# Four units' statistics move to ScalarE, and three sums go ahead of a reciprocal

## The chip, the cores and the metric

The kernel runs on all 8 cores of one Trainium2 chip, one sample of the batch on each core. A core has TensorE (PE, matmuls into PSUM), VectorE (DVE), ScalarE (ACT), GpSimd (POOL) and SyncE (SP, which here only starts transfers), and 16 DMA engines. The metric is the device time in microseconds of the slowest core. The parameters are copied to all cores; nothing is exchanged between them.

## What is computed

Per sample, x is 256 channels by 16384 tokens (128 x 128). Cut to what matters:

```python
g = _gn(x)                                        # GroupNorm: 32 groups of 8 channels, over all tokens
qkv = einsum('bchw,oc->bhwo', g, w_qkv) + b_qkv   # 16 heads, q, k, v of 16 each
k, v = _layernorm(k, kln_w, kln_b), _layernorm(v, vln_w, vln_b)   # over the 16 of a head, ddof=1
kv = einsum('bnhd,bnhe->bhde', k, v) / n          # 16 x 16 per head, a sum over all tokens
out = x + einsum('bnhd,bhde->bnhe', q, kv)
```

The mean and variance of GroupNorm need all tokens of a channel before the first token can be normalised. The sum over all tokens (kv) must be complete before the first token of the output can be made. So there are three stages with a barrier between each two.

## The kernel before, in words

The channels are two halves of 128 (one per partition), the tokens 32 units of 512, or 64 steps of 256.

Stage one (0 to about 66 us). SP loads x in transfers of two units (512 KB), first the 16 transfers of half 0, then those of half 1. VectorE takes mean and variance of each unit with one bn_stats (`unit_stats`, L745), and joins the 32 results of a half with bn_aggr (`channel_stats`, L749). TensorE then averages over the 8 channels of a group: `mean_over_group` (L1033) and `square_over_group` (L1037) are two tiny matmuls, with VectorE between them (`group_mean`) and ScalarE and VectorE behind them (`group_std`, `group_scale`). Ahead of this the weights are prepared: GpSimd scales them (L484), ScalarE rounds them to fp16 (`w_hi`, L592), GpSimd takes the remainder (`w_lo`, L488). When half 0 has its scale, ScalarE, GpSimd and VectorE normalise units of it and TensorE projects 16 "early" steps with half 0 alone, while VectorE goes on with the bn_stats of half 1 (the "window", about 41 to 64 us).

Stage two (66 to about 238 us). For each step TensorE projects k and v, VectorE adds the bias into a ring of eight slots (`add_bias`, L839), ScalarE squares (`squares`, L654), VectorE sums the squares (`sum_squares`, L845), ScalarE takes roots (L660), GpSimd adds epsilon and multiplies the two sigmas (`sigmas`, L507 and L511), VectorE inverts (`invert`, L852, for two steps at once), GpSimd scales v (`scale_v`, L519), and TensorE adds the step to kv (`accumulate`, L1107). The last two steps, 62 and 63, are finished by VectorE alone: `last_scales` (L944, L946, L947) and three `scale_last` (L951). Step 63 is handled in two tiles. `read_sums` (L859) then takes the sums out, and a short chain of small matmuls and VectorE operations gives the matrix of stage three.

Stage three (about 242 to 327 us). `mix` multiplies this matrix with all tokens, ScalarE scales the result out of PSUM, and SP stores it.

The order of work on each engine is the order of the code. Nothing is scheduled by a table around the change. `unread` issues matmuls whose result nobody reads, to fill TensorE's idle time. They stand in TensorE's queue like any other: what is behind them waits for them. Ahead of the first group of them stand waits for `w_hi` and `w_lo` (`setup_hi`, `setup_lo`). The numbers of fillers at the end of stage two are in the loop over `zip(range(STEPS - LAG + 1, STEPS), ...)`, one number for each of the steps 58 to 63.

Of the kernel before, what the change touches and what calls it, by code (L numbers as in the profile page):

```python
# [20 lines left out]
P = 128  # L21
# [6 lines left out]
KV = 2 * HEADS * J  # L28
# [4 lines left out]
UNIT = 2 * STEP  # L33
UNITS = N // UNIT
STEPS = N // STEP
# [7 lines left out]
LAG = 7  # L43
# [29 lines left out]
RELOADED = 22  # L73
KEPT = UNITS - RELOADED
AHEAD = 1

Y_SCALE = 64.0
W_SCALE = 1024.0
# [8 lines left out]
fp32 = mybir.dt.float32  # L87
# [36 lines left out]
def build(nc, x, w_qkv, k_rows, vln_w, vln_b, consts, out):  # L124
# [5 lines left out]
    with ctx:  # L130
        def sb(name, shape, dt):
            return ctx.enter_context(nc.sbuf_tensor(name, shape, dt))

        def sem(name):
            return ctx.enter_context(nc.semaphore(name))
# [20 lines left out]
        l_sc = sb("l_sc", [P, 2, PACK], fp32)  # L156
        stats = sb("stats", [P, HALVES, UNITS, 6], fp32)
        chan = sb("chan", [P, HALVES, 2], fp32)
        dev = sb("dev", [P, HALVES], fp32)
        dev2 = sb("dev2", [P, HALVES], fp32)  # L160
        gn_eps = sb("gn_eps", [P, 1], fp32)
# [122 lines left out]
        x_again = {u: sem(f"x_again{u}") for u in range(KEPT, UNITS, 2)}  # L284
        stored = [sem(f"stored{i}") for i in range(OUTS)]
        stats_done = sem("stats_done")
        chan_ready = sem("chan_ready")
        dev_ready = sem("dev_ready")
        group_sum = sem("group_sum")
# [52 lines left out]
        def first_place(u, a):  # L342

            if (u, a) == (0, 1):
                return first_x
            if a == 1 and u >= KEPT:
                return passing[:, (u - KEPT) % PASSING, :]
            return place(u, a)
# [42 lines left out]
        @block.sync  # L391
        def _(sp):
            with nc.allow_non_contiguous_dma(reason="small parameters"):
                sp.dma_start(wt[:, 0:PAIRS // 2, 0:C], weights[:, 0:PAIRS // 2, :]).then_inc(weights_in, 16)
                sp.dma_start(tab2, consts[0:PAIR, C_KEPT:C_QL]).then_inc(pair_tables_in, 16)

            for (u, units, a), loaded in x_in.items():
                to = first_place(u, a)
                if units == 2 and a == 1 and u >= KEPT:
                    i = (u - KEPT) % PASSING  # L400
                    to = passing[:, i:i + 2, :]
                elif units == 2:
                    to = xw[:, u + a * UNITS:u + a * UNITS + 2, :]
                if a == 1 and u >= KEPT + PASSING:
                    sp.wait_ge(stats_done, UNITS + u - PASSING + units)
                tokens = x_v[:, a, u * UNIT:(u + units) * UNIT]
                if units == 2:
                    tokens = tokens.rearrange("p (i t) -> p i t", t=UNIT)
                sp.dma_start(to, tokens).then_inc(loaded, 16)  # L409

            for u, loaded in x_again.items():
                last = ((u - KEPT + 2) * UNIT - 1) // (GT * KV)
                sp.wait_ge(biased, EARLY_AT[last] + 1)
                to = early[:, (u - KEPT) * UNIT:(u - KEPT + 2) * UNIT]
                sp.dma_start(to, x_v[:, 1, u * UNIT:(u + 2) * UNIT]).then_inc(loaded, 16)

            for k in range(STEPS):
                u, half = k // 2, k % 2
                for i, tok in enumerate(out_parts(k)):
                    sp.wait_ge(evacuated, k + 1 + i)  # L420
                    sp.dma_start(out_v[:, half, u * UNIT:(u + 1) * UNIT][:, tok], o_sb[:, k % OUTS, tok])\
                      .then_inc(stored[k % OUTS], 16)
            for i in range(OUTS):
                sp.wait_ge(stored[i], 16 * sum(len(out_parts(k)) for k in range(i, STEPS, OUTS)))

        @block.gpsimd
        def _(pool):
# [9 lines left out]
            def keep_diagonal(t, size, above):  # L437

                blocks = t.rearrange("p (k c) -> p k c", c=size)
                nc.gpsimd.affine_select(blocks, blocks, [[-size, P // size], [0, size]], ALU.is_ge, 0.0, base=0,  # L440
                                        channel_multiplier=1).then_inc(blocks_above, 1)
                pool.wait_ge(blocks_above, above)
                nc.gpsimd.affine_select(blocks, blocks, [[size, P // size], [0, size]], ALU.is_ge, 0.0, base=size - 1,
                                        channel_multiplier=-1).then_inc(blocks_made, 1)
# [7 lines left out]
                                    channel_multiplier=-1).then_inc(blocks_made, 1)  # L452
            keep_diagonal(avg, GROUP, 1)
            keep_diagonal(mask, D, 2)

            pool.wait_ge(setup_kl, 3)
            pool.wait_ge(pair_tables_in, 16)
# [101 lines left out]
        def _(act):  # L559
# [27 lines left out]
            nc.scalar.activation(g_mat[:, 1, :], blend[:, 1, 0:C + 1], ACT.Copy).then_inc(act_setup, 1)  # L587
            act.wait_ge(setup_norms, 1)
            nc.scalar.activation(norms_kept, norms_spread, ACT.Copy).then_inc(setup_norms_kept, 1)
            act.wait_ge(setup_ws, 3)  # L590
            for a in range(HALVES):
                nc.scalar.activation(w_hi[:, a, :], ws[:, a, :], ACT.Copy).then_inc(setup_hi, 1)  # L592
# [138 lines left out]
        def _(dve):  # L731
# [7 lines left out]

            def unit_stats(a, units):  # L740
                for u in units:
                    load = next(c for c in x_in if c[2] == a and c[0] <= u < c[0] + c[1])
                    if u == load[0]:
                        dve.wait_ge(x_in[load], 16)
                    dve.bn_stats(stats[:, a, u, :], first_place(u, a)).then_inc(stats_done, 1)  # L745

            def channel_stats(a):
                dve.wait_ge(stats_done, UNITS * (a + 1))
                dve.bn_aggr(chan[:, a, :], stats[:, a, :, :]).then_inc(chan_ready, 1)  # L749

            def group_mean(a):
# [91 lines left out]
            def sum_squares(s, tiles=ALL):  # L843
                dve.wait_ge(squared, s + 1 + tiles.start)
                dve.tensor_reduce(sigma[:, s % SIGS, tiles, :],  # L845
                                  squares_at(s).rearrange("p (t h j) -> p t h j", t=GT, j=J)[:, tiles, :, :],
                                  AX.X, ALU.add).then_inc(summed, 1)

            def invert(b):
                dve.wait_ge(sig_kv_ready, b + 1)  # L850
                both = sig_kv[:, 2 * b % SIGS:2 * b % SIGS + 2, :, :]
                dve.reciprocal(both, both).then_inc(inv_ready, 1)  # L852
# [119 lines left out]
                if w in CHORE_AT:  # L972
                    chore(CHORE_AT.index(w) + 3)

            invert(STEPS // 2 - 2)
            sum_squares(STEPS - 2)
            for tiles in LAST_TILES:
                sum_squares(STEPS - 1, tiles)
            last_scales()
            scale_last(STEPS - 2)  # L980
            for tiles in LAST_TILES:
# [7 lines left out]
        def _(pe):  # L989
# [174 lines left out]
            def unread(count, into=blend[:, 0, 0:KV]):  # L1164

                for _ in range(count):
                    pe.matmul(into, w_hi[:, 0, 0:P], w_hi[:, 1, :], start=True, stop=True)

            for left, count in ((15, 3), (12, 4), (9, 4), (6, 2)):
                pe.wait_ge(stats_done, UNITS - left)
                unread(count)
            mean_over_group(0)
            unread(3)
# [10 lines left out]
            for s in range(STEPS):  # L1186
# [8 lines left out]
                if s >= LAG and s % 2 == 1:  # L1195
                    accumulate(s - LAG)
                    accumulate(s - LAG + 1)
            for s, waiting in zip(range(STEPS - LAG + 1, STEPS), (0, 11, 2, 6, 0, 0)):
                accumulate(s)
                unread(waiting, small[:, 0:KV])  # L1200
            multiply_t()
# [61 lines left out]
```

## Time and profile before

| | |
|---|---|
| time, median of 3 runs | 328.35 us (328.07 to 328.59) |
| profiled execution, its own time | 328.76 us |
| span of its slowest core (core 4) | 327.0 us |
| spans of the eight cores | 324.9 to 327.0 us |
| PE, ACT, DVE, POOL busy | 93%, 68%, 65%, 56% of the span |
| chain that ended last, by engine | PE 39%, POOL 26%, DVE 16%, DMA 9% |

The profile is one execution; a row of its timeline gives the start in microseconds from the first instruction, the duration, the engine, the line of the code, and in brackets how long the engine was idle before it and what released it. The time of an execution is its span and some 1.8 us around it. Rows are of core 4 where nothing else is said.

### The profile page before, as it was taken

How to read it: one execution, taken by the hardware profiler on the slowest of the kernel's cores; microseconds unless marked ns; L12 is line 12 of the kernel's file. 1: busy time of each engine (PE TensorE's matmuls, PEld its weight loads, DVE VectorE, ACT ScalarE, POOL GpSimd, SP SyncE). 2: the span in 40 equal slices, each digit the busy share in tenths (PEclk: the TensorE clock that was granted, in tenths of full speed). 3: DMA queues.
4: the chain of work that ended last, by engine and by line, in shares of the span. 5: the costliest groups of instructions: out<-in, count | busy, mean ns of one | idle time of the engine just before them, and what ended most of it. 6: DMA issues, size and time to landing. Idle time of an engine off the chain costs nothing.

```text
span 327.0 us, 8107 instructions; the slowest of 8 cores (324.9 to 327.0 us)
## 1 busy us (share of the span) xinstructions
PE 303.0 (93%) x3412; PEld 154.7 (47%) x3412; DVE 212.1 (65%) x284; ACT 220.9 (68%) x328; POOL 183.8 (56%) x222
## 2 busy tenths in 40 slices
PE   7841899799999999999999999999899999999996
PEld 6620344344555555555554455555454444444443
DVE  0599799859999998999999999989730000000000
ACT  1212198789979789698986988965426556656655
POOL 4217188539999989999897998996500000000000
PEclk9755799999999999999999999999999999999999
DMA  6999999200201222012220220000005555555555
GB/s 158 289 322 329 323 326 330 87 2 0 66 11 57 68 64 68 9 61 66 66 66 4 66 66 3 4 3 2 2 34 207 211 194 201 213 199 198 211 204 192
DMA packets 17149, 40.73 MB, mean 125 GB/s; under 512 B 2256, under 2 KB 3288, under 8 KB 17112
## 3 DMA queue, kind: packets, MB, share of 16 engines
q1 hardware_dynamic: 16352, 39.77, 36.2%
q8 instruction: 27, 0.44, 0.6%
q10 hardware_dynamic: 760, 0.44, 0.6%
q14 instruction: 10, 0.08, 0.1%
HBM read 23.42 MB, written 16.78 MB: 123 GB/s over the span
## 4 chain that ended last, share of the span: by engine, by line
PE 39%; POOL 26%; DVE 16%; DMA 9%; SPq 4%; issue 3%; ACT 2%; DVEq 0%; ACTq 0%
POOL kv L519 10%; POOL xw L500 8%; DMA xw<-in_x 6%; PE prod L1129 5%; PE prod L1125 5%; PE prod L1124 5%; DVE sigma L845 4%; DVE stats L745 4%; SPq L409 4%; POOL early L500 3%; PE blend L1124 3%; PE blend L1129 3%; PE blend L1125 3%; DMA kv<-in_x 3%; PE prod L1043 3%
## 5 line engine op out<-in xcount | busy, mean ns | idle before, releaser
L654 ACT ACTIVATE sq<-kv 128x960 f32<-128x960 f32 (+1 forms) x65 | 64.0, 986 | 21.9 <-DVE kv L839 21.4
L845 DVE TENSOR_REDUCE sigma<-sq 128x64 f32<-128x960 f32 (+1 forms) x65 | 73.0, 1125 | 0.0
L519 POOL TENSOR_TENSOR kv<-kv,sig_kv 128x512 f32<-128x512 f32 x62 | 65.6, 1060 | 8.4 <-DVE sig_kv L852 8.4
L500 POOL TENSOR_TENSOR xw<-ys,xw 128x512 f16<-128x512 f32 (+1 forms) x41 | 47.1, 1149 | 18.9 <-ACT xw L624 11.1
L676 ACT ACTIVATE kv<-prod,shift,out_scale 128x512 f32<-128x512 f32 (+1 forms) x42 | 32.3, 772 | 21.3 <-PE prod L1129 21.3
L1043 PE MATMUL prod<-w_hi,xw 128*128 128x480 f16 x112 | 41.2, 367 | 0.8 <-POOL early L500 0.8
L1044 PE MATMUL prod<-w_lo,xw 128*128 128x480 f16 x112 | 41.0, 366 | 0.0
L1045 PE MATMUL prod<-w_hi,xw 128*128 128x480 f16 x112 | 41.0, 366 | 0.0
L839 DVE TENSOR_TENSOR kv<-prod,bias 128x960 f32<-128x960 f32 x31 | 35.1, 1131 | 0.5 <-PE prod L1045 0.4
L745 DVE BATCH_NORM_STATS2 stats<-xw 128x6 f32<-128x512 f32 x41 | 25.6, 681 | 11.5 <-DMA xw<-in_x 11.4
L618 ACT ACTIVATE ys<-xw,y_shift,y_scale 128x512 f32<-128x512 f32 x38 | 30.3, 801 | 0.0
L676 ACT ACTIVATE kv<-blend,shift,out_scale 128x512 f32<-128x512 f32 x22 | 17.1, 777 | 18.6 <-PE blend L1129 18.6
L1107 PEld LDWEIGHTS acc<-kv 128*32 128x32 f32 x2048 | 21.1, 110 | 14.8 <-issue 11.5
L1107 PE MATMUL acc<-kv 128*32 128x32 f32 x2048 | 25.0, 199 | 1.5 <-POOL kv L519 1.0
L500 POOL TENSOR_TENSOR early<-ys,early 128x512 f16<-128x512 f32 x22 | 25.6, 1164 | 0.0
L624 ACT ACTIVATE xw<-ys 128x512 f16<-128x512 f32 x40 | 24.6, 618 | 0.2
L1043 PE MATMUL prod<-w_hi,early 128*128 128x480 f16 x60 | 22.0, 367 | 0.0
L1045 PE MATMUL prod<-w_hi,early 128*128 128x480 f16 x60 | 22.0, 366 | 0.0
L1044 PE MATMUL prod<-w_lo,early 128*128 128x480 f16 x60 | 22.0, 366 | 0.0
L852 DVE RECIPROCAL sig_kv<-sig_kv 128x64 f32<-128x64 f32 x31 | 17.0, 549 | 7.4 <-POOL sig_kv L511 7.3
L1043 PE MATMUL blend<-w_hi,xw 128*128 128x480 f16 x56 | 20.6, 367 | 0.0
L1044 PE MATMUL blend<-w_lo,xw 128*128 128x480 f16 x56 | 20.5, 366 | 0.0
(206 smaller groups left out, 570.7 us busy)
## 6 DMA issues: line engine op xcount, KB each, us to landing
out<-kv SPq DMA_DIRECT2D x63, 256.0 KB, 2.1
xw<-in_x SPq DMA_DIRECT2D x20, 512.0 KB, 17.4
early<-in_x SPq DMA_DIRECT2D x11, 512.0 KB, 3.7
kv<-in_x SPq DMA_DIRECT2D x10, 512.0 KB, 19.4
kv<-in_x SPq DMA_DIRECT2D x3, 256.0 KB, 8.8
early<-in_w_qkv ACTq DMA_DIRECT2D x1, 384.0 KB, 7.6
early<-in_w_qkv SPq DMA_DIRECT2D x1, 384.0 KB, 7.0
xw<-in_x SPq DMA_DIRECT2D x1, 256.0 KB, 21.4
```

Of the source, the lines that this page charges most:

```text
L500: nc.gpsimd.tensor_tensor(y_lo(u, a)[:, tok], ys[:, q % YS, tok], y_hi(u, a)[:, tok], ALU.subtract).then_inc(split_ready, 1)
L519: nc.gpsimd.tensor_tensor(v, v, sig_kv[:, s % SIGS, :, :, None].to_broadcast([P, GT, HEADS, D]), ALU.mult).then_inc(v_scaled, 1)
L618: nc.scalar.activation(ys[:, q % YS, :], place(u, a), ACT.Identity, scale=y_scale[:, a:a + 1], bias=y_shift[:, a:a + 1]).then_inc(normed, 1)
L654: nc.scalar.activation(squares_at(s).rearrange("p (t h j) -> p t h j", t=GT, j=J)[:, tiles, :, :], kv[:, s % KVS, tiles, :, 0:J], ACT.Squa ...
L676: nc.scalar.activation(o_sb[:, k % OUTS, tok], (mix_bank(k), small)[i][:, tok], ACT.Identity, scale=out_scale[:, half:half + 1], bias=shif ...
L745: dve.bn_stats(stats[:, a, u, :], first_place(u, a)).then_inc(stats_done, 1)
L839: dve.tensor_tensor(kv[:, s % KVS, tiles, :, 0:J], sums_of(s)[:, tiles, :].rearrange("p t (h j) -> p t h j", j=J), other, ALU.add).then_in ...
L845: dve.tensor_reduce(sigma[:, s % SIGS, tiles, :], squares_at(s).rearrange("p (t h j) -> p t h j", t=GT, j=J)[:, tiles, :, :], AX.X, ALU.ad ...
L1043: pe.matmul(o, hi, w_hi[:, a, :], start=first, stop=False)
L1044: pe.matmul(o, hi, w_lo[:, a, :], start=False, stop=False)
L1045: return pe.matmul(o, lo, w_hi[:, a, :], start=False, stop=last)
L1107: ins = pe.matmul(acc[r:r + PACK, g * PACK:(g + 1) * PACK], kv[:, i, t, HEADS + h:HEADS + h + PACK // D, :], kv[:, i, t, h:h + PACK // D, ...
```

## The change

Two places are touched, and the fillers beside each.

1. Units 16, 17, 20 and 21 of half 0 get no bn_stats. ScalarE reads each of them twice: a Copy with an accumulator output gives the sum, a Square with minus the mean as bias and an accumulator output gives the sum of squared deviations. Small Copies write both into the fields of `stats` that bn_stats would have written (the element counts are set by GpSimd). All of it stands in ScalarE's code behind the copy of the norm rows and ahead of the rounding of `w_hi`.
2. At the end of stage two the last `invert`, for steps 60 and 61, goes behind the three `sum_squares` of steps 62 and 63.

The fillers now use `minus_scale` in the place of `w_hi`; in stage one there are 6 and 5 ahead of the mean instead of 3, 4, 4 and 2, and behind steps 59 and 61 there are 14 and 0 instead of 11 and 6.

```diff
+STATS_BY_SCALAR = (16, 20)
+STATS_HERE = UNITS - 2 * len(STATS_BY_SCALAR)
...
+            for u in STATS_BY_SCALAR:
+                nc.gpsimd.memset(stats[:, 0, u:u + 2, 0:6:3], UNIT / 2.0).then_inc(counts_set, 1)
...
+            for n, u in enumerate(STATS_BY_SCALAR):
+                act.wait_ge(x_in[(u, 2, 0)], 16)
+                for i in range(2):
+                    nc.scalar.activation(ys[:, i, :], first_place(u + i, 0), ACT.Copy,
+                                         accum_out=unit_sums[:, n, i:i + 1]).then_inc(unit_summed, 1)
+                act.wait_ge(unit_summed, 2 * n + 2)
+                nc.scalar.activation(minus_means[:, n, :], unit_sums[:, n, :], ACT.Copy,
+                                     scale=-1.0 / UNIT).then_inc(means_turned, 1)
+                act.wait_ge(means_turned, n + 1)
+                for i in range(2):
+                    nc.scalar.activation(ys[:, 2 + i, :], first_place(u + i, 0), ACT.Square, bias=minus_means[:, n, i:i + 1],
+                                         accum_out=about_means[:, n, i:i + 1]).then_inc(squared_about, 1)
...
             act.wait_ge(setup_ws, 3)
...
             def channel_stats(a):
-                dve.wait_ge(stats_done, UNITS * (a + 1))
+                dve.wait_ge(stats_done, STATS_HERE + UNITS * a)
+                if a == 0:
+                    dve.wait_ge(counts_set, len(STATS_BY_SCALAR))
+                    dve.wait_ge(stats_by_scalar, 2 * len(STATS_BY_SCALAR))
                 dve.bn_aggr(chan[:, a, :], stats[:, a, :, :]).then_inc(chan_ready, 1)
...
-            invert(STEPS // 2 - 2)
             sum_squares(STEPS - 2)
             for tiles in LAST_TILES:
                 sum_squares(STEPS - 1, tiles)
+            invert(STEPS // 2 - 2)
             last_scales()
...
-            for left, count in ((15, 3), (12, 4), (9, 4), (6, 2)):
-                pe.wait_ge(stats_done, UNITS - left)
+            for left, count in ((8, 6), (6, 5)):
+                pe.wait_ge(stats_done, STATS_HERE - left)
                 unread(count)
...
-            for s, waiting in zip(range(STEPS - LAG + 1, STEPS), (0, 11, 2, 6, 0, 0)):
+            for s, waiting in zip(range(STEPS - LAG + 1, STEPS), (0, 14, 2, 0, 0, 0)):
```

ScalarE's order in stage one, before, from the copy of the norm rows on:

```order
L589 ACTIVATE early<-prod 128x128 [waits setup_norms]
L592 ACTIVATE w_hi<-early 128x480 [waits setup_ws]
L592 ACTIVATE w_hi<-early 128x480
L593 ACTIVATE bias<-early 128x480
L594 ACTIVATE sq<-early 128x480
L605 ACTIVATE x_scale<-small,gn_eps 128x1 [waits group_sum]
```

And now, where the second of two equal groups (units 20 and 21) stands in full:

```order
L618 ACTIVATE stats<-unit_sums 128x4
L621 ACTIVATE stats<-about_means 128x4 [waits squared_about]
L608 ACTIVATE ys,unit_sums<-xw 128x512 [waits x_in_0_20]
L608 ACTIVATE ys,unit_sums<-xw 128x512
L611 ACTIVATE minus_means<-unit_sums 128x2 [waits unit_summed]
L615 ACTIVATE ys,about_means<-xw,minus_means 128x512 [waits means_turned]
L615 ACTIVATE ys,about_means<-xw,minus_means 128x512
L618 ACTIVATE stats<-unit_sums 128x4
L621 ACTIVATE stats<-about_means 128x4 [waits squared_about]
L626 ACTIVATE w_hi<-early 128x480 [waits setup_ws]
L626 ACTIVATE w_hi<-early 128x480
```

Two groups of seven instructions now stand ahead of the rounding of `w_hi`.

TensorE's order in the same stretch, before:

```order
L1167 MATMUL blend<-w_hi 128x480 [waits stats_done,setup_lo,setup_hi]
L1167 MATMUL blend<-w_hi 128x480 x2
L1167 MATMUL blend<-w_hi 128x480 [waits stats_done]
L1167 MATMUL blend<-w_hi 128x480 x3
L1167 MATMUL blend<-w_hi 128x480 [waits stats_done]
L1167 MATMUL blend<-w_hi 128x480 x3
L1167 MATMUL blend<-w_hi 128x480 [waits stats_done]
L1167 MATMUL blend<-w_hi 128x480
L1033 MATMUL small<-chan,tab 128x1 [waits chan_ready,blocks_made]
```

And now:

```order
L1206 MATMUL blend<-minus_scale 128x480 [waits stats_done,setup_lo,setup_hi]
L1206 MATMUL blend<-minus_scale 128x480 x5
L1206 MATMUL blend<-minus_scale 128x480 [waits stats_done]
L1206 MATMUL blend<-minus_scale 128x480 x4
L1072 MATMUL small<-chan,tab 128x1 [waits chan_ready,blocks_made]
L1206 MATMUL blend<-minus_scale 128x480 x3
```

Eleven fillers instead of thirteen stand ahead of the mean over the group, and the first still waits for `w_hi` and `w_lo`.

VectorE's order at the end of stage two, before, from the last `add_bias` on:

```order
L839 TENSOR_TENSOR kv<-prod,early 128x64x15 [waits early_kept,projected,kv_done]
L845 TENSOR_REDUCE sigma<-sq 128x64 [waits squared]
L852 RECIPROCAL sig_kv<-sig_kv 128x64 [waits sig_kv_ready]
L845 TENSOR_REDUCE sigma<-sq 128x64 [waits squared]
L845 TENSOR_REDUCE sigma<-sq 128x32 [waits squared] x2
L944 TENSOR_TENSOR kv<-sigma,eps_h 128x128 [waits sigma_ready]
L946 TENSOR_TENSOR sig_kv<-kv 128x64 [waits dve_step]
```

And now:

```order
L878 TENSOR_TENSOR kv<-prod,early 128x64x15 [waits early_kept,projected,kv_done]
L884 TENSOR_REDUCE sigma<-sq 128x64 [waits squared] x2
L884 TENSOR_REDUCE sigma<-sq 128x32 [waits squared] x2
L891 RECIPROCAL sig_kv<-sig_kv 128x64 [waits sig_kv_ready]
L983 TENSOR_TENSOR kv<-sigma,eps_h 128x128 [waits sigma_ready]
L985 TENSOR_TENSOR sig_kv<-kv 128x64 [waits dve_step]
```

The reciprocal for steps 60 and 61 now stands between the last sum and the first operation of `last_scales`.

## Rows read from the trace of the kernel before

**Rows 1.** Span and mean granted TensorE clock of two cores.
```profile
core 2: 326.8 us, clock 0.958
...
core 4: 327.0 us, clock 0.963
```

**Rows 2.** Chain that ended last, in order of time: start us, us, what.
```profile
15.27 19.70 DMA xw<-in_x
...
48.29 9.28 DMA kv<-in_x
```

**Rows 3.** Timeline of VectorE, core 4, stage one, bn_stats of half 0.
```profile
17.20 2.55 DVE L745 BATCH_NORM_STATS2 stats<-xw 128x6 f32<-128x512 f32 x4 [0.34 <-DMA xw<-in_x]
...
30.72 2.54 DVE L745 BATCH_NORM_STATS2 stats<-xw 128x6 f32<-128x512 f32 x4 [0.53 <-DMA xw<-in_x]
```

**Rows 4.** Timeline of VectorE, core 1, the same stretch.
```profile
27.30 9.59 DVE L745 BATCH_NORM_STATS2 stats<-xw 128x6 f32<-128x512 f32 x16
```

**Rows 5.** Timeline of ScalarE, core 4, stage one.
```profile
28.48 1.10 ACT L592 ACTIVATE w_hi<-early 128x480 f16<-128x480 f32 x2 [9.09 <-POOL early L484]
...
40.81 0.80 ACT L618 ACTIVATE ys<-xw,y_shift,y_scale 128x512 f32<-128x512 f32 x1
41.64 0.63 ACT L624 ACTIVATE xw<-ys 128x512 f16<-128x512 f32 x1
```

**Rows 6.** Timeline of TensorE, core 4, stage one.
```profile
31.41 5.32 PE L1167 MATMUL blend<-w_hi 128*128 128x480 f16 x13 [7.15 <-DVE stats L745]
37.48 0.35 PE L1033 MATMUL small<-chan,tab 128*128 128x1 f32 x2 [0.76 <-DVE chan L749]
```

**Rows 7.** Busy times in a stretch, core 4; then PEclk, DMA share, GB/s.
```profile
36.20:36.40 0.20, 0.20 (x2) 0.00 (x0) 0.17 (x2) 0.00 (x0) 0.00 (x0) 0.50 1.04 338
```

**Rows 8.** Timeline of VectorE, core 4, end of the window.
```profile
63.54 1.02 DVE L749 BATCH_NORM_AGGREGATE chan<-stats 128x2 f32<-128x192 f32 x1
```

**Rows 9.** Timeline of VectorE, core 2, start and end of the window.
```profile
38.52 0.16 DVE L754 COPY gmean<-small 128x1 f32<-128x1 f32 x1 [0.56 <-PE small L1033]
...
63.29 1.02 DVE L749 BATCH_NORM_AGGREGATE chan<-stats 128x2 f32<-128x192 f32 x1
```

**Rows 10.** Timeline of VectorE, core 4, end of stage two.
```profile
231.77 0.55 DVE L852 RECIPROCAL sig_kv<-sig_kv 128x64 f32<-128x64 f32 x1 [1.41 <-POOL sig_kv L511]
232.24 2.21 DVE L845 TENSOR_REDUCE sigma<-sq 128x64 f32<-128x960 f32 x3
234.74 0.38 DVE L944 TENSOR_TENSOR kv<-sigma,eps_h 128x128 f32<-128x128 f32 x1 [0.29 <-ACT sigma L665]
235.15 0.27 DVE L946 TENSOR_TENSOR sig_kv<-kv 128x64 f32<-128x64 f32 x1
...
236.05 1.36 DVE L951 TENSOR_TENSOR kv<-kv,sig_kv 128x512 f32<-128x512 f32 x3
237.87 0.42 DVE L859 TENSOR_TENSOR kv<-acc,tab 128x256 f32<-128x256 f32 x1 [0.46 <-PE acc L1107]
```

**Rows 11.** Timeline of ScalarE, core 4, end of stage two.
```profile
230.61 1.08 ACT L654 ACTIVATE sq<-kv 128x480 f32<-128x480 f32 x2
...
234.48 0.23 ACT L665 ACTIVATE sigma<-sigma 128x32 f32<-128x32 f32 x1 [0.33 <-DVE sigma L845]
```

**Rows 12.** Timeline of GpSimd, core 4, end of stage two.
```profile
232.40 2.07 POOL L519 TENSOR_TENSOR kv<-kv,sig_kv 128x512 f32<-128x512 f32 x2 [0.67 <-DVE sig_kv L852]
```

**Rows 13.** Timeline of TensorE, core 4, end of stage two.
```profile
234.53 0.46 PE L1107 MATMUL acc<-kv 128*32 128x32 f32 x32
```

**Rows 14.** Timeline of VectorE and GpSimd, core 4, middle of stage two.
```profile
174.09 1.59 DVE L803 TENSOR_SCALAR stats<-ident,d_row 128x128 f32<-128x128 f32 x2
174.53 1.06 POOL L519 TENSOR_TENSOR kv<-kv,sig_kv 128x512 f32<-128x512 f32 x1
...
184.54 1.15 POOL L500 TENSOR_TENSOR early<-ys,early 128x512 f16<-128x512 f32 x1
185.18 0.59 DVE L811 TENSOR_TENSOR l_sc<-l_mat,f_turned 128x64 f32<-128x64 f32 x1
```

More of the change, by code:

```diff
@@ L158, in build @@
         chan = sb("chan", [P, HALVES, 2], fp32)
+        unit_sums = sb("unit_sums", [P, len(STATS_BY_SCALAR), 2], fp32)
+        minus_means = sb("minus_means", [P, len(STATS_BY_SCALAR), 2], fp32)
+        about_means = sb("about_means", [P, len(STATS_BY_SCALAR), 2], fp32)
         dev = sb("dev", [P, HALVES], fp32)
@@ L286, in build @@
         stats_done = sem("stats_done")
+        counts_set = sem("counts_set")
+        unit_summed = sem("unit_summed")
+        means_turned = sem("means_turned")
+        squared_about = sem("squared_about")
+        stats_by_scalar = sem("stats_by_scalar")
         chan_ready = sem("chan_ready")
@@ L404, in _ @@
                 if a == 1 and u >= KEPT + PASSING:
-                    sp.wait_ge(stats_done, UNITS + u - PASSING + units)
+                    sp.wait_ge(stats_done, STATS_HERE + u - PASSING + units)
                 tokens = x_v[:, a, u * UNIT:(u + units) * UNIT]
@@ L589, in _ @@
             nc.scalar.activation(norms_kept, norms_spread, ACT.Copy).then_inc(setup_norms_kept, 1)
+            for n, u in enumerate(STATS_BY_SCALAR):
[10 more added lines that the diff above has]
+                                         accum_out=about_means[:, n, i:i + 1]).then_inc(squared_about, 1)
+                wide_sums, wide_squares = (t[:, n, :, None].to_broadcast([P, 2, 2]) for t in (unit_sums, about_means))
+                nc.scalar.activation(stats[:, 0, u:u + 2, 1:6:3], wide_sums, ACT.Copy,
+                                     scale=1.0 / UNIT).then_inc(stats_by_scalar, 1)
+                act.wait_ge(squared_about, 2 * n + 2)
+                nc.scalar.activation(stats[:, 0, u:u + 2, 2:6:3], wide_squares, ACT.Copy,
+                                     scale=0.5).then_inc(stats_by_scalar, 1)
             act.wait_ge(setup_ws, 3)
@@ L741, in unit_stats @@
                 for u in units:
+                    if a == 0 and u // 2 * 2 in STATS_BY_SCALAR:
+                        continue
                     load = next(c for c in x_in if c[2] == a and c[0] <= u < c[0] + c[1])
@@ L1166, in unread @@
                 for _ in range(count):
-                    pe.matmul(into, w_hi[:, 0, 0:P], w_hi[:, 1, :], start=True, stop=True)
-            for left, count in ((15, 3), (12, 4), (9, 4), (6, 2)):
-                pe.wait_ge(stats_done, UNITS - left)
+                    pe.matmul(into.rearrange("p (k c) -> p k c", c=KV // 4), minus_scale[:, :],
+                              minus_scale[:, None, 0:KV // 4].to_broadcast([P, 4, KV // 4]), start=True, stop=True)
+            for left, count in ((8, 6), (6, 5)):
+                pe.wait_ge(stats_done, STATS_HERE - left)
                 unread(count)
```

## The prediction, made before the changed kernel ran

> **What bounds the kernel now.** I read the spans of the cores first, then the chain of waits in order of time, then the timelines of the engines around the two places that the change touches, each on the slowest core and on one or two others.
>
> The spans say that no core stands far behind: core 4 ends last and core 2 is 0.2 us shorter [rows 1]. The change must help all of the late cores, or it helps none.
>
> Stage one is a race between loads and bn_stats. On core 4 the chain runs through a load that lands at 15.27 + 19.70 = 34.97 [rows 2], so the last two bn_stats of half 0 start when their data arrives, and two of them (half of 2.54 [rows 3]) and the aggregation stand behind it until TensorE's mean at 37.48 [rows 6]. VectorE also stood idle ahead of the transfers that begin at units 8 and 24, for 0.34 and 0.53 us [rows 3]. Core 1 is different: there 16 bn_stats run without a gap, 9.59 us from 27.30 to 36.89 [rows 4].
>
> The end of stage two is a relay. VectorE waits 1.41 us for GpSimd's product, inverts, and only then sums the squares of 62 and 63 [rows 10]. ScalarE's roots follow the sums, VectorE's own last scales follow the roots, TensorE's last accumulation follows them, and `read_sums` starts at 237.87. Nothing of stage three can start before, so a microsecond here is a microsecond of the span.
>
> **The four units in stage one.** Removed: four bn_stats at 2.54 / 4 = 0.64 us [rows 3], 2.5 us of VectorE. On core 4 this buys nothing: the last load lands when it lands, two bn_stats follow, and their four missing sisters only lengthen the idle time before. On core 1 up to some 0.7 us could come free, until the loads bind there too.
>
> Added on ScalarE, per group of two units: two Copies of 0.63, two Squares of at most 0.80 (the price of an Identity with two pointer operands [rows 5]), and three small ones at about 0.23 [rows 11]: 1.26 + 1.60 + 0.69 = 3.55 us. Neighbours overlap by about 0.1 each, which gives 3.0 at the least. What the accumulator output costs no row shows. I bound it by nothing and by another small instruction of 0.23 for each of the four, so a group takes 3.0 to 4.3 us; I take 3.5, near the plain sum of rows.
>
> When are they done? Loads of two units land 1.69 us apart: VectorE waited for the one of unit 8 until 17.20 and for the one of unit 24 until 30.72, eight loads later [rows 3]. So units 16 and 17 are there at 23.9, and 20 and 21 at 27.3. ScalarE is idle for 9.09 us up to 28.48 [rows 5]; the two groups end at 23.9 + 7.0 = 30.9. This is 2.4 us after `w_hi` begins now.
>
> Behind `w_hi` stands a queue. Now it goes from 28.48 to the first filler at 31.41 [rows 5, 6], 2.93 us by way of GpSimd's `w_lo`. Then the first filler starts at 30.9 + 2.9 = 33.8. A filler takes 5.32 / 13 = 0.41 us [rows 6] at the granted clock of 0.50, the lower level of 1.2 GHz, which core 4 still has at 36.2 [rows 7]. Eleven take 4.5 us, to 38.3. The mean over the group stands behind them, and is ready to start at 37.48. Up to 0.8 us late on core 4; less if the clock rises during the fillers.
>
> Does this reach the end? In the window core 4 takes 63.54 - 37.88 = 25.66 us from `group_mean` (0.40 behind the matmul at 37.48) to its second aggregation, core 2 only 63.29 - 38.52 = 24.77 [rows 8, 9]. The 0.89 more is waiting for loads of half 1. These sit in a full queue (issued at 48.29, landing 9.28 later [rows 2]) and don't come later when VectorE does. So core 4 absorbs 0.8. Core 2's matmul stands at 38.52 - 0.40 = 38.12 now, so fillers until 38.3 cost it 0.2. Stage one as a whole: core 4 0, core 2 +0.2 us.
>
> **The order at the end of stage two.** VectorE is free at 231.77 - 1.41 = 230.36 [rows 10]. The squares of 62 are done by then, those of 63 at 230.61 + 1.08 = 231.69 [rows 11], before the third sum wants them. So the sums run from 230.4 to 232.6 instead of to 234.45. The last root (0.23) ends at 232.87 instead of 234.71. The reciprocal now runs from 232.55 to 233.1; L944 follows at 233.0 instead of 234.74, 1.7 us earlier.
>
> The price: GpSimd's two `scale_v` of 60 and 61 waited for the reciprocal and start at 233.15 instead of 232.40, 2.07 us [rows 12], until 235.2. Before, they ended at 234.47, ahead of L944. Now they lie beside L944, L946 and L951, each of which reads two tensors from SBUF, as GpSimd's operations do.
>
> What that does can be seen in the middle of the stage [rows 14]. L811 is a product of 64 elements, like L946, which takes 0.27 alone [rows 10]. Beside GpSimd it took 0.59 and ended at 185.77, 0.08 us behind GpSimd's L500 (185.69). The two L803 behind 174.09 took 1.59 and ended 0.1 us behind the L519 that ended at 175.59: the second waited out a whole GpSimd operation. GpSimd lost nothing visible. So VectorE's operation waits for the end of the GpSimd operation that runs.
>
> Played through: L944 starts at 233.0, before GpSimd's 233.15, and takes the port until 233.38. The first L519 runs until 234.4. L946 waits and ends at 234.5. The reciprocal L947, with one input, ends at 235.1 (0.55, as L852). The second L519 runs until 235.45. L951 waits for it and takes 1.36: 236.8 instead of 237.41. The accumulations of 61 and 62 find their place before that. TensorE follows by the same 0.46, and `read_sums` starts at 237.2: -0.65 us.
>
> The Trainium skill, "SBUF — State Buffer", section "SBUF: two separate sides", says that VectorE and GpSimd share one port pair, that it is an exclusive lock held for the whole instruction, and that a VectorE operation with two SBUF inputs falls under it. By that rule the sum is the -0.65 just made, and without it the -1.35 of the first rival; this case's rows side with the rule.
>
> **The fillers.** Fourteen take as long as GpSimd's later start leaves idle, and the six taken away stood where TensorE now has accumulations. Their operands cost no columns more or less. I count 0; if TensorE's clock fell to its lower level here, the first matmuls of stage three would run at half rate, some tenths to a few microseconds.
>
> **The sum.** Core 4: 327.0 - 0.65 = 326.35. Core 2: 326.8 + 0.2 - 0.65 = 326.35. So -0.65 on the slowest, and about +0.1 for whichever core meets the worst clock: -0.55. Against the profiled execution (328.76 us: the span and 1.76 around it) this is 328.2; that execution lies 0.4 above the median of the runs, 328.35, so the forecast is 327.8.
>
> **Rivals.**
>
> *The port costs nothing there.* Then L944 to L951 keep their 2.67 us: L951 ends at 235.7. TensorE is next: step 61 can only be accumulated behind GpSimd's 235.2, then 62 and 63, at less than 0.46 each [rows 13], to 236.4. `read_sums` at 236.5, -1.35: 327.0 us. For it: the blocked rows are few. Against it: all of them end on GpSimd's boundary.
>
> *GpSimd gets the port first.* L944 leads by only 0.15 us. If it is late, it waits for the first L519 (to 234.2), L946 for the second (to 235.2), and L947 and L951 follow: 235.3 + 0.55 + 1.4 = 237.25. -0.15, with +0.1 of stage one: 328.3 us.
>
> *ScalarE is late and the fillers hold the mean (slower).* With 4.3 us for a group the two end at 32.5, the fillers run from 35.4 to 39.9. Core 2's mean is then 1.8 us late, core 4's 2.4, of which it absorbs 0.9. The three fillers that follow, at 0.41, hold the second tiny matmul for another 0.4. Core 2: 326.8 + 2.2 - 0.65 = 328.35, +1.35: 329.7 us. It decides from about 4.0 us for a group (+0.7 or more). For it: the accumulator's price is unknown and the fillers wait for `w_lo`. Against it: each of the four accumulators would have to cost a whole small instruction more, with no overlap anywhere.
>
> *All cores are bound by VectorE in stage one,* as core 1 is. Then 0.5 us comes free on top of the 0.65: 327.3 us. Against it: rows 2.
>
> **How the numbers follow.** A difference of 0.2%, 0.66 us, is about what a measurement of this kernel can tell from none; the bounds are 327.7 and 329.0. The forecast has 0.42, the free port 0.16, GpSimd first 0.17, late ScalarE 0.17, VectorE-bound cores 0.08. Faster: all of the free port and of the last, 0.24, and 0.16 of the forecast, which lies just inside: 0.40. Slower: 0.15 of late ScalarE, 0.01 of others. The rest, 0.44, is no difference. The range goes from the free port with a little, 326.8, to 329.1, short of the whole of late ScalarE.
>
> **What would show it.** Step by step: VectorE's idle time before the last loads of half 0 grows on all cores, and the last bn_stats end where they did. A group on ScalarE takes about 3.5 us, and `w_hi` starts near 31. The first filler is near 33.8, and the mean over the group starts right behind the eleventh. From `group_mean` to the second aggregation core 4's stretch shrinks. At the end the three sums begin 1.9 us earlier relative to the last `add_bias`, L946 lasts over 1 us with its end on GpSimd's boundary, and `read_sums` starts 0.65 us earlier relative to the same `add_bias`. Wrong would be: a group over 4 us, a mean over 1 us late, or L946 at 0.27 us beside a running `scale_v`.

## The result, and the profile after

| | before | after |
|---|---|---|
| median of 14 runs, us | 328.49 (327.74 to 331.55) | 327.43 (327.14 to 327.85) |
| profiled execution, us | 328.76 | 327.64 |
| spans of the cores, us | 324.9 to 327.0 | 323.9 to 325.9 |

The ratio after to before is 0.9957, 95% interval 0.9938 to 0.9976: 0.43% faster, 1.06 us by the medians and 1.41 by the ratio. The forecast was 327.8 us, 0.55 us faster, with a range from 326.8 to 329.1. The measured time lies inside the range, but the gain is about twice the forecast one, so at least one of its terms should be too small. Medians and ratios at the full clock are of executions in which neither die ran longer than the other at a lower clock.

The head of the page after (span, then busy time of each engine, then the chain by engine):

```profile
span 325.9 us, 8118 instructions; the slowest of 8 cores (323.9 to 325.9 us)
PE 302.2 (93%) x3407; PEld 154.8 (48%) x3407; DVE 210.1 (64%) x280; ACT 227.2 (70%) x350; POOL 184.2 (57%) x224
PE 50%; DVE 18%; POOL 17%; DMA 6%; issue 3%; SPq 2%; ACT 2%; DVEq 0%; ACTq 0%
```

Busy shares hardly moved and do not show where a microsecond went. The spans do: the slowest core is 1.1 us shorter than the slowest before [rows 1]. The two places of the change must be read one by one.

**End of stage two.** The timeline of VectorE after, core 4 (start, duration, engine, line, operation; in brackets the idle time ahead and who ended it). It answers to [rows 10]:

```profile
227.63 1.09 DVE L878 TENSOR_TENSOR kv<-prod,early 128x960 f32<-128x960 f32 x1
228.64 3.42 DVE L884 TENSOR_REDUCE sigma<-sq 128x64 f32<-128x960 f32 x4
231.98 0.54 DVE L891 RECIPROCAL sig_kv<-sig_kv 128x64 f32<-128x64 f32 x1
232.44 0.31 DVE L983 TENSOR_TENSOR kv<-sigma,eps_h 128x128 f32<-128x128 f32 x1
232.79 0.99 DVE L985 TENSOR_TENSOR sig_kv<-kv 128x64 f32<-128x64 f32 x1
233.81 0.55 DVE L986 RECIPROCAL sig_kv<-sig_kv 128x64 f32<-128x64 f32 x1
234.40 1.52 DVE L990 TENSOR_TENSOR kv<-kv,sig_kv 128x512 f32<-128x512 f32 x3
236.38 0.42 DVE L898 TENSOR_TENSOR kv<-acc,tab 128x256 f32<-128x256 f32 x1 [0.46 <-PE acc L1146]
```

GpSimd's two last `scale_v` beside it, and two rows of TensorE, same core:

```profile
232.60 2.11 POOL L533 TENSOR_TENSOR kv<-kv,sig_kv 128x512 f32<-128x512 f32 x2 [1.46 <-DVE sig_kv L891]
...
233.72 0.46 PE L1146 MATMUL acc<-kv 128*32 128x32 f32 x32 [0.39 <-POOL kv L533]
...
234.76 1.55 PE L1146 MATMUL acc<-kv 128*32 128x32 f32 x96
```

The last `add_bias` is the mark from which to measure. In the trace of before, core 4, it is this row:

```profile
228.21 1.09 DVE L839 TENSOR_TENSOR kv<-prod,early 128x960 f32<-128x960 f32 x1
```

From there `read_sums` came after 237.87 - 228.21 = 9.66 us. Now it comes after 236.38 - 227.63 = 8.75, and so it does on all eight cores. That is -0.91 us. VectorE's 1.41 us of idle time ahead of the reciprocal is gone; in its place stands the product L985 with 0.99 us where it took 0.27 [rows 10]. It isn't idle time, it is a longer duration. TensorE's matmuls for step 60 start at 233.72, just behind the first `scale_v`, and L985 ends at 233.78: that fits a wait for that boundary.

**Stage one.** ScalarE's first group of two units, core 4 (`ACTIVATION_READ_ACCUMULATOR` is the accumulator output, a row of its own), then `w_hi`:

```profile
24.42 0.61 ACT L608 ACTIVATE ys<-xw 128x512 f32<-128x512 f32 x1
24.94 0.19 ACT L608 ACTIVATION_READ_ACCUMULATOR ys<-xw 128x1 f32 x1
...
25.40 0.72 ACT L615 ACTIVATE ys<-xw,minus_means 128x512 f32<-128x512 f32 x1
...
30.38 1.08 ACT L626 ACTIVATE w_hi<-early 128x480 f16<-128x480 f32 x2
```

A group takes 3.3 us (two of them from 23.79 to 30.38). VectorE of the same core:

```profile
28.95 2.55 DVE L781 BATCH_NORM_STATS2 stats<-xw 128x6 f32<-128x512 f32 x4 [1.97 <-DMA xw<-in_x]
...
35.49 1.28 DVE L781 BATCH_NORM_STATS2 stats<-xw 128x6 f32<-128x512 f32 x2 [0.71 <-DMA xw<-in_x]
...
38.37 0.16 DVE L793 COPY gmean<-small 128x1 f32<-128x1 f32 x1 [0.54 <-PE small L1072]
```

The longest idle time ahead of one of these later loads was 0.53 us [rows 3] and is 1.97 us now; the last bn_stats still follow the last load. The fillers and the mean behind them, on core 4 and then on core 0, each with the row of the aggregation and a row of busy times in a stretch, whose last three columns are the granted clock, the DMA share and GB/s:

```profile
33.29 4.42 PE L1206 MATMUL blend<-minus_scale 128*128 128x480 f16 x11 [8.69 <-POOL w_lo L502]
36.81 1.02 DVE L788 BATCH_NORM_AGGREGATE chan<-stats 128x2 f32<-128x192 f32 x1
37.98 0.35 PE L1072 MATMUL small<-chan,tab 128*128 128x1 f32 x2 [0.27 <-DVE chan L788]
...
38.10:38.30 0.20, 0.20 (x3) 0.19 (x4) 0.00 (x0) 0.00 (x0) 0.00 (x0) 1.00 0.94 348
```

```profile
33.62 4.56 PE L1206 MATMUL blend<-minus_scale 128*128 128x480 f16 x11 [8.80 <-POOL w_lo L502]
36.91 1.02 DVE L788 BATCH_NORM_AGGREGATE chan<-stats 128x2 f32<-128x192 f32 x1
38.08 0.56 PE L1072 MATMUL small<-chan,tab 128*128 128x1 f32 x2
...
38.67 0.16 DVE L793 COPY gmean<-small 128x1 f32<-128x1 f32 x1 [0.74 <-PE small L1072]
...
38.10:38.30 0.20, 0.20 (x3) 0.20 (x3) 0.00 (x0) 0.00 (x0) 0.00 (x0) 0.50 0.99 328
```

On both cores the mean starts 0.15 us behind the end of the aggregation (37.83 and 37.93), so the fillers hold it on neither. Yet VectorE waits 0.54 us on core 4 and 0.74 on core 0: the two small matmuls take 0.35 us at the full clock and 0.56 where the granted clock is still 0.50, its lower level. Core 5 is like core 0. On core 6 the mean comes later than that:

```profile
33.37 4.56 PE L1206 MATMUL blend<-minus_scale 128*128 128x480 f16 x11 [8.15 <-POOL w_lo L502]
36.29 1.02 DVE L788 BATCH_NORM_AGGREGATE chan<-stats 128x2 f32<-128x192 f32 x1
37.73 0.39 PE L1072 MATMUL small<-chan,tab 128*128 128x1 f32 x2
```

It starts 0.42 us behind the aggregation (37.31) instead of 0.15, right behind the fillers. So cores 0, 3, 5 and 6 wait 0.74 to 0.84 us, and the fillers hold the mean on two of them, by 0.17 us on core 3 and 0.27 on core 6. A wait over 0.54 us does not by itself show a held mean; core 3 of the kernel before waited 0.74 us too.

### The profile page after: what moved, and what is told of

Its sections match the earlier page's. It is cut to its first block, busy times and chain, and to the rows that moved or that the text cites. A ratio compares the mean times of both kernels' runs of the same rounds, so it can differ in the third digit from the quotient of the medians.

```text
span 325.9 us, 8118 instructions; the slowest of 8 cores (323.9 to 325.9 us)
## 1 busy us (share of the span) xinstructions
PE 302.2 (93%) x3407; PEld 154.8 (48%) x3407; DVE 210.1 (64%) x280; ACT 227.2 (70%) x350; POOL 184.2 (57%) x224
## 4 chain that ended last, share of the span: by engine, by line
PE 50%; DVE 18%; POOL 17%; DMA 6%; issue 3%; SPq 2%; ACT 2%; DVEq 0%; ACTq 0%
POOL kv L533 7%; DVE stats L781 6%; DMA xw<-in_x 6%; PE prod L1168 5%; PE prod L1164 5%; PE prod L1163 5%; DVE sigma L884 5%; PE prod L1082 4%; PE prod L1084 4%; PE prod L1083 4%; POOL early L514 4%; DVE kv L878 3%; PE blend L1163 3%; PE blend L1168 3%; PE blend L1164 3%
## 5 line engine op out<-in xcount | busy, mean ns | idle before, releaser
L781 DVE BATCH_NORM_STATS2 stats<-xw 128x6 f32<-128x512 f32 x37 | 23.3, 682 | 14.4 <-DMA xw<-in_x 14.4
L1082 PE MATMUL blend<-w_hi,xw 128*128 128x480 f16 x56 | 20.6, 367 | 0.0
L1084 PE MATMUL blend<-w_hi,xw 128*128 128x480 f16 x56 | 20.5, 366 | 0.0
```

What stands on the lines that cost most here:

```text
L1082: pe.matmul(o, hi, w_hi[:, a, :], start=first, stop=False)
L1084: return pe.matmul(o, lo, w_hi[:, a, :], start=False, stop=last)
```

## The experiments

They ask three things: which part of the change brings the gain, whether the product L985 waits for GpSimd's boundary, and whether the held mean costs anything. In the first and the third set the mean granted clock of TensorE was 0.85 to 0.90 on all cores instead of 0.96, and the kernel before took 355.8 and 357.8 us. Those times are compared only within their set, and the stretch from the last `add_bias` to `read_sums` with the 10.33 us that the new order takes there on most cores. It is longer than 8.75 us because VectorE waits inside it for ScalarE's squares: 1.59 us ahead of its last three sums, on some cores about 2.5 us. From these three sums to `read_sums` every core took 6.58 to 6.61 us in the order alone and in the variants that change only stage one, whichever wait it had, so this shorter stretch is the safer measure there.

### First set: the parts alone, and two mendings

**The order alone** (the kernel before with the new order and its fillers):

```diff
-            invert(STEPS // 2 - 2)
             sum_squares(STEPS - 2)
             for tiles in LAST_TILES:
                 sum_squares(STEPS - 1, tiles)
+            invert(STEPS // 2 - 2)
...
-            for s, waiting in zip(range(STEPS - LAG + 1, STEPS), (0, 11, 2, 6, 0, 0)):
+            for s, waiting in zip(range(STEPS - LAG + 1, STEPS), (0, 14, 2, 0, 0, 0)):
```

> The kernel before with the new order at the end of stage two and its fillers (14 and 0) alone. Theory: the order is nearly all of the gain. From the start of the last add_bias to the start of read_sums 8.75 us, as in the changed kernel, instead of 9.66; the time 0.9 us under the kernel before. Rival, that the four units give half of the gain: the same 8.75 us, but the whole changed kernel is some 0.5 us faster than this one in the same rounds, and this kernel's slowest core stands out as core 4 did.

**The statistics alone** (the changed kernel, and the diff above undone):

> The kernel before with ScalarE's statistics of four units and the fillers of stage one alone; the end of stage two as before. Theory: VectorE waits for loads there, so 0 to -0.2 us against the kernel before, and 9.66 us from the last add_bias to read_sums. Rival, VectorE-bound cores in most executions: -0.5 us. Second rival, the late w_hi costs: +0.3 us.

**The last scales with an operand in PSUM.** The last roots, the sum of v's sigma and epsilon, and the last inverses lie in PSUM, so that no VectorE operation beside GpSimd's two `scale_v` reads two tensors from SBUF. It takes one small operation more, and ScalarE copies v's sigmas to their column:

```diff
-                nc.scalar.activation(t, t, ACT.Sqrt, scale=1.0 / (D - 1)).then_inc(sigma_ready, 1)
+                nc.scalar.activation(last_roots[:, s - (STEPS - 2), tiles, :], t, ACT.Sqrt,
+                                     scale=1.0 / (D - 1)).then_inc(sigma_ready, 1)
...
-                own(dve.tensor_tensor(scale, k_and_v[:, :, 0:HEADS], k_and_v[:, :, HEADS:], ALU.mult))
+                dve.tensor_tensor(scale, v_sums, k_and_v[:, :, 0:HEADS], ALU.mult).then_inc(v_sums_ready, 1)
```

> The changed kernel, with the last roots, v's half of the last sigmas and the last inverses in PSUM (in the idle banks of blend), so that no VectorE operation of last_scales and scale_last reads two tensors from SBUF; there is one small VectorE operation more, and ScalarE copies v's half to its place. Theory, that VectorE waits for GpSimd's port: the product of 64 elements takes about 0.3 us instead of 1.0, the three products with v end before or with GpSimd's second scale_v, and from the last add_bias to read_sums it is 8.2 to 8.4 us instead of 8.75 (then GpSimd's scale_v of step 61 and three accumulations bound it); 0.3 to 0.5 us faster than the changed kernel. Rival, that the 1.0 us are something else (the result of a just finished operation, say): the product stays at 1.0 and the stretch grows by the extra operation to about 8.95.

**Fillers that do not wait for `w_hi` and `w_lo`,** released in five portions as VectorE goes on:

```diff
-            pe.wait_ge(setup_hi, 3)
-            pe.wait_ge(setup_lo, 2)
+            pe.wait_ge(act_setup, 2)
...
-            for left, count in ((8, 6), (6, 5)):
+            for left, count in ((8, 5), (6, 3), (4, 3), (2, 4), (0, 2)):
```

> The changed kernel, with the waits for w_hi and w_lo moved behind the fillers of stage one, and 5, 3, 3, 4 and 2 fillers after 20, 22, 24, 26 and 28 bn_stats. Theory: the eleven fillers held the mean over the group by 0.2 to 0.3 us on four of eight cores; here group_mean waits 0.54 us on every core, and the time is 0 to 0.2 us under the changed kernel. Rival, that the clock decides: more fillers at other times change the granted clock of the first projections, and the time moves by it in either direction.

| | median, us | stretch, us | L985, us | wait for the mean |
|---|---|---|---|---|
| before | 355.8 | - | - | - |
| order alone | 354.5 | 10.33 | 0.99 | 0.54 on all cores |
| statistics alone | 355.7 | 11.05 | 0.27 | 0.54 to 1.41 |
| last scales in PSUM | 354.8 | 9.80 on six cores, 10.60, 10.73 | 0.27 | 0.54 to 1.65 |
| fillers not held | 356.1 | 10.33 | - | 0.54 on all cores |

The runs of one kernel spread over 3 to 21 us here, so the times settle nothing. The stretches do. The order alone makes the whole shortening. With the operand in PSUM L985 falls from 0.99 to 0.27 us and the stretch by 0.53 more. The two cores at 10.60 and 10.73 us had the longer wait for the squares; from the three sums on, all eight took 6.05 to 6.09 us instead of 6.59. The statistics alone keep the old order and with it the long stretch, but their core 6 shows how far the fillers can hold the mean:

```profile
33.79 4.56 PE L1206 MATMUL blend<-minus_scale 128*128 128x480 f16 x11 [9.15 <-POOL w_lo L502]
38.14 0.43 PE L1072 MATMUL small<-chan,tab 128*128 128x1 f32 x2
```

The aggregation on that core ended at 37.19, and the mean was taken at 38.14, with no idle time of TensorE ahead of it: 0.80 us later than 0.15 behind the aggregation. The most was 1.04 us, on core 2 of the last scales in PSUM. With the new waits for the fillers this is gone on all eight cores.

### Second set: the same on a chip whose clock is whole

> The changed kernel once more, in the same rounds as the next three, to split its gain into parts. Expected 1.0 to 1.4 us under the kernel before, 8.75 us from the last add_bias to read_sums (10.33 us where the clock is throttled as in the first four runs).

> The new order at the end of stage two alone, again, since the first run of it met a throttled chip. Theory, that the order is nearly all: 0.8 to 1.0 us under the kernel before, and within 0.3 us of the changed kernel. Rival, that the four units give half: 0.5 us over the changed kernel.

> ScalarE's statistics of four units alone, again. Theory: 0 to -0.3 us against the kernel before. On the cores where the mean over the group waits for the eleven fillers, group_mean waits 0.7 to 1.4 us instead of 0.54. Rival: -0.5 us from VectorE-bound cores.

**Both mendings together** (the changed kernel with the diffs of the third and the fourth experiment):

> The changed kernel with both mendings: last_scales and scale_last by way of PSUM, and the waits for w_hi and w_lo behind the fillers (5, 3, 3, 4, 2 of them). Theory: group_mean waits 0.54 us on all cores, the product of 64 elements takes 0.27 us, the end of stage two is 0.53 us shorter than in the changed kernel; 0.4 to 0.9 us under the changed kernel. Rival: the slowest core is set by its loads, so of the fillers' part nothing is seen, and 0.4 to 0.5 us are.

| | median, us | ratio (95% interval) | stretch, us |
|---|---|---|---|
| before, 31 runs | 330.14 | 1 | 9.65 |
| the change | 329.03 | 0.9974 (0.9959 to 0.9989) | 8.75 |
| order alone | 329.24 | 0.9972 (0.9958 to 0.9987) | 8.75 |
| statistics alone | 329.43 | 0.9985 (0.9974 to 0.9996) | 9.64 |
| both mendings | 328.34 | 0.9952 (0.9936 to 0.9967) | 8.22 |

The order alone is 0.90 us faster by the medians, and its stretch is 0.90 shorter: what is won there reaches the end in full. With the statistics on top the kernel is 0.2 us faster by the medians and not faster by the ratio. Yet the statistics without the new order are 0.5 (ratio) to 0.7 us (medians) faster than before, while their stretch is the old one. That is more than the 0 to 0.3 expected and as much as its rival, cores bound by VectorE, would give. The two parts do not add up, and no row of their traces says why.

Did some core have bn_stats as its bound, as core 1 did [rows 4]? In the order alone, which has the old 32 bn_stats, no core of this set did. Core 2, the slowest:

```profile
26.29 3.65 DVE L745 BATCH_NORM_STATS2 stats<-xw 128x6 f32<-128x512 f32 x6
30.14 2.69 DVE L745 BATCH_NORM_STATS2 stats<-xw 128x6 f32<-128x512 f32 x4 [0.20 <-DMA xw<-in_x]
...
36.82 1.29 DVE L745 BATCH_NORM_STATS2 stats<-xw 128x6 f32<-128x512 f32 x2 [0.77 <-DMA xw<-in_x]
```

Two of eight did in the order alone of the first set. With the profile of before that makes three of 24 core profiles, so the loads are the bound of most.

Both mendings together are the fastest version found, 1.8 us under the kernel before by the medians and 0.7 us under the change. The intervals against the kernel before overlap a little with those of the change, so the 0.7 us rest on the stretch, 0.53 us shorter on all eight cores, more than on the times. VectorE, then GpSimd and TensorE, core 2:

```profile
235.34 0.27 DVE L996 TENSOR_TENSOR kv<-blend,eps_h 128x64 f32<-128x64 f32 x1
235.64 0.27 DVE L998 TENSOR_TENSOR blend<-blend,kv 128x64 f32<-128x64 f32 x1
235.94 0.57 DVE L1000 RECIPROCAL blend<-blend 128x64 f32<-128x64 f32 x1
236.54 1.35 DVE L1005 TENSOR_TENSOR kv<-kv,blend 128x512 f32<-128x512 f32 x3
238.51 0.42 DVE L908 TENSOR_TENSOR kv<-acc,tab 128x256 f32<-128x256 f32 x1 [0.62 <-PE acc L1160]
```

```profile
235.26 2.07 POOL L538 TENSOR_TENSOR kv<-kv,sig_kv 128x512 f32<-128x512 f32 x2 [1.45 <-DVE sig_kv L901]
...
237.39 1.06 PE L1160 MATMUL acc<-kv 128*32 128x32 f32 x96
```

The product (now L998) lies in the middle of GpSimd's first `scale_v` and takes 0.27 us. The three `scale_last` (L1005) run beside the second and take 1.35, what they took with GpSimd idle [rows 10]. VectorE is done at 237.89, GpSimd at 237.33. The first of the three accumulations needs GpSimd's step 61, and they start at 237.39: GpSimd's second `scale_v` is what binds now. GpSimd's pair takes 2.07 us again, as in the kernel before.

### Third set: the rest

**Four units left out of the statistics.** Units 16, 17, 20 and 21 are read by neither engine and the aggregation joins 28 results, so mean and variance of half 0 are those of 28 units:

```diff
-            for n, u in enumerate(STATS_BY_SCALAR):
-                act.wait_ge(x_in[(u, 2, 0)], 16)
...
-                dve.bn_aggr(chan[:, a, :], stats[:, a, :, :]).then_inc(chan_ready, 1)
+                dve.bn_aggr(chan[:, a, :], stats[:, a, 0:STATS_HERE if a == 0 else UNITS, :]).then_inc(chan_ready, 1)
```

> The changed kernel, whose statistics of half 0 leave out units 16, 17, 20 and 21: neither VectorE nor ScalarE takes them, and bn_aggr joins 28 results. So stage one has the smaller VectorE work without any delay of w_hi. Theory, that loads bound stage one: within 0.2 us of the changed kernel, and group_mean waits 0.54 us on every core. Rival, that ScalarE's delay cancels a gain of the removed bn_stats: 0.3 us or more under the changed kernel.

**The PSUM operand alone:**

> The changed kernel with last_scales and scale_last by way of PSUM alone, again, as its first run met a throttled chip. 8.22 us from the last add_bias to read_sums instead of 8.75, and 0.4 to 0.5 us under the changed kernel; the kernel with both mendings is then at most 0.3 us faster than this one.

**The reciprocal one place earlier,** behind the sum of step 62 and ahead of the two sums of step 63:

```diff
             sum_squares(STEPS - 2)
+            invert(STEPS // 2 - 2)
             for tiles in LAST_TILES:
                 sum_squares(STEPS - 1, tiles)
-            invert(STEPS // 2 - 2)
```

> The changed kernel with the last invert between the sum of step 62 and the two sums of step 63. GpSimd's scale_v come 0.75 us earlier, VectorE's last scales 0.75 us later. With the port: L944's sum waits for GpSimd's second scale_v, then the chain runs free; from the last add_bias to read_sums 8.9 to 9.2 us. Without the port it would be 8.7. The kernel before had 9.65, the changed one 8.75, so 0.2 to 0.4 us slower than the changed kernel.

**The fillers alone:**

> The changed kernel with the waits for w_hi and w_lo behind the fillers and 5, 3, 3, 4, 2 of them, again. group_mean waits 0.54 us on every core. The slowest core gains only where it was held; 0 to 0.3 us under the changed kernel.

| | median, us | stretch, us | wait for the mean |
|---|---|---|---|
| before | 357.8 | - | - |
| four left out | 357.8 | 10.33 to 11.25 | 0.54 on six cores, 0.71, 1.02 |
| PSUM operand alone | 355.9 | 9.80 | 0.54 to 1.04 |
| reciprocal one place earlier | 358.0 | 10.66 to 10.76 on cores 0 to 3, 11.48 to 11.59 on the others | - |
| fillers alone | 357.3 | 10.33 to 11.25 | 0.54 on six cores, 0.70, 0.74 |

The stretches over 11 us are of cores 4 to 7, which waited about 2.5 us for the squares instead of 1.59; only the PSUM operand alone had 1.59 us on all cores. From the last three sums to `read_sums` the four kernels took 6.59 to 6.61, 6.05 to 6.06, 6.92 to 7.02 and 6.58 to 6.61 us on all eight cores, in the order of the table.

The earlier reciprocal is the sharpest test of the port, because with a free port it would gain 0.05 us, by the estimate made for it from the rows, and with a held one it must lose. It lost 0.33 to 0.43 on all eight cores. VectorE and GpSimd, core 0:

```profile
245.74 1.15 DVE L884 TENSOR_REDUCE sigma<-sq 128x64 f32<-128x960 f32 x1 [1.59 <-ACT sq L688]
...
246.97 0.56 DVE L891 RECIPROCAL sig_kv<-sig_kv 128x64 f32<-128x64 f32 x1
...
248.89 1.03 DVE L983 TENSOR_TENSOR kv<-sigma,eps_h 128x128 f32<-128x128 f32 x1 [0.30 <-ACT sigma L699]
249.95 0.27 DVE L985 TENSOR_TENSOR sig_kv<-kv 128x64 f32<-128x64 f32 x1
```

```profile
247.61 2.08 POOL L533 TENSOR_TENSOR kv<-kv,sig_kv 128x512 f32<-128x512 f32 x2 [0.67 <-DVE sig_kv L891]
```

The long operation is now L983, with 1.03 us: it came 0.2 us after the second `scale_v` began (247.61 + 1.04) and ended at 249.92, though GpSimd was done at 249.69. L985, with GpSimd idle, is back at 0.27. The wait moved to whichever operation with two SBUF inputs meets GpSimd.

Four units left out brings no gain that this set can tell, and one core still has its mean held: without ScalarE's groups the eleven fillers start at 33.61 on core 1, and the mean comes 0.55 us late. There the delay comes from the placing of the fillers, not from ScalarE's statistics. The 0.71 us of core 5 are the slow matmuls again. The fillers alone missed their expectation of 0.54 us on two cores, 5 and 6, which waited 0.70 and 0.74. But the fillers did not hold the mean there. On core 5 the aggregation ended at 36.67, and TensorE had been idle for 0.57 us:

```profile
36.82 0.52 PE L1071 MATMUL small<-chan,tab 128*128 128x1 f32 x2 [0.57 <-DVE chan L788]
```

The pair took 0.52 us, at a granted clock of 0.50 from 36.9 to 37.1, and on core 6 it took 0.56, 0.14 us behind the aggregation. So the mean was not held on any core in the three runs with these fillers.

## Why the prediction came out as it did

- **The order's mechanism: right.** L985 lasts 0.99 us with its end on GpSimd's boundary, close to what "L946 lasts over 1 us" (its line before) had said. Three runs bear it out: the wait goes away with a PSUM operand, moves to L983 with the reciprocal one place earlier, and is there in the order alone. The Trainium skill, "SBUF — State Buffer", section "SBUF: two separate sides", says that whichever of the two starts first holds the port pair for its whole instruction and the other blocks. The 0.99, 1.03 and 0.27 us agree with that for VectorE. For GpSimd the rows show much less of it: L983 ran until 232.75, 0.15 us into GpSimd's pair and with two SBUF inputs, and the pair grew by only 0.04 us in all.
- **The order's size: the step that was mis-sized.** Forecast -0.65, measured -0.91, in two terms. "L944 takes the port until 233.38" put GpSimd back by some 0.2 us. It was put back by 0.04: the pair took 2.11 us instead of 2.07, and ended 7.08 us behind the start of `add_bias`, not 7.24. And "L951 waits for it and takes 1.36": the wait and the three operations ended 235.92 - 234.71 = 1.21 us behind GpSimd, so a part of the first was done beside it. Together 0.26 to 0.30 us.
- **ScalarE's price: right, near the sum of rows.** 3.3 us for a group, forecast 3.5, bounds 3.0 to 4.3. The accumulator output costs about 0.09 us each: 24.42 - 23.79 = 0.63 us from one Copy to the next where 0.54 would be (0.63 less the 0.09 by which neighbours overlap).
- **Fillers and mean: right in place, wrong in which core and how much.** The first filler came at 33.3 to 33.6 us on four cores and at 32.0 to 32.5 on the others, forecast 33.8 for core 4, and fillers took 0.40 to 0.41 each while the clock was at its lower level. Core 4 was said to be up to 0.8 us late. Its loads landed later than in the profile of before, its aggregation ended at 37.83, and it was not held; cores 3 and 6 were, by 0.17 and 0.27. In other profiles with these fillers it was up to 1.04 us on one core, and which core is held changes from one profile to the next. That the two matmuls of the mean take 0.2 us more at the lower clock was no term of the sum.
- **Rivals.** The free port (-1.35) falls with L985's 0.99 us; GpSimd first (-0.15) with L983's 0.31; late ScalarE with the 3.3 us. That all cores are bound by VectorE falls with three of 24 core profiles, though the statistics alone gained the 0.5 us that this rival named.
- **What stays open.** The order explains 0.91 of 1.06 us (medians) or 1.41 (ratio). The rest, 0.15 to 0.5, and the 0.5 to 0.7 that the statistics brought alone, would have to come from stage one, where no trace shows a shorter path to the mean. In the second set the time from `group_mean` to the second aggregation was 25.3 us on average over the cores of the order alone and 24.8 to 24.9 in the three kernels with ScalarE's statistics. That is one profile of each, and the order alone is not slower for it than the change by the ratio, so it explains nothing yet. Part of it may be scatter: the ratio of the same changed kernel came out as 0.9957 and as 0.9974 in two sets, 0.56 us apart. The forecast took 0 to +0.2 us for stage one; the statistics alone, 0.5 to 0.7 us faster, speak against a loss there, and the order's term alone is 0.26 us of the 0.5 to 0.9 us by which the gain was underrated. So the range held, but the sum did not come out term by term.

## What to carry to other kernels

When an order of work moves one engine's operations beside another's, count those of VectorE that read two tensors from SBUF while GpSimd runs, and place each at a boundary by the trace; a wait of this kind shows as a long duration, never as idle time. Where such an operation is on the path, one operand in PSUM frees it: here 0.53 us for one small operation more. And statistics taken off an engine that waits for loads should bring little; here they brought nothing clear on top of the new order and 0.5 to 0.7 us without it, which the traces leave unexplained. Look at all the cores, in more than one profile, before paying for that with another engine's queue, and look at the clock in the row before a longer wait is put down to a queue.

## What was not expected of the hardware

- The accumulator output of ScalarE is an instruction of its own in the trace, 0.19 us long. It begins 0.09 us before its own operation ends and ends 0.10 us after the next has begun.
- By the times of both, VectorE's short operation went between two of GpSimd's that follow each other directly, and GpSimd lost only 0.04 us by it.
- The two 128x1 matmuls of the mean took 0.35 us at the full granted clock and 0.52 to 0.56 at 0.50, with TensorE free ahead of them or just done.
- Two of the three sets met a chip with TensorE's clock at 0.85 to 0.90 on all cores. One row of the order alone there (span, mean granted clock), and one of the change as first measured:

```profile
core 4: 351.3 us, clock 0.872
```

```profile
core 4: 325.4 us, clock 0.958
```

With 9% less clock this kernel, in which TensorE is busy for 93% of the span, was 8% longer. A gain of 1 us could not be timed there; only stretches of the trace could be compared.
